# Layernorm statistics of y on another engine, and new orders, in a fused cross-attention and quantised FFN kernel

### What is the reference?

```python
# x, ctx_4096: (32, 128, 1024) f32; w_gate, w_up: (512, 1024); w_down: (1024, 512), all holding whole numbers
def xattn(query, key):
    a = einsum('bqd,bkd->bqk', query, key)
    return einsum('bqk,bkd->bqd', softmax(a), key)

def dynamic_quant(x, inv_smooth):
    xs = x * inv_smooth
    scale = maximum(max(abs(xs), axis=-1) / 127, 1e-8)
    return clip(round(xs / scale), -127, 127), scale

def ffn(x):                                   # x in bf16
    qg, sg = dynamic_quant(x, inv_gate); qu, su = dynamic_quant(x, inv_up)
    gate = qg @ w_gate.T * sg * s_wgate;  up = qu @ w_up.T * su * s_wup
    inter = clip(silu(gate) * up, -10, 10).astype(bf16)
    qi, si = dynamic_quant(inter, inv_inter)
    return qi @ w_down.T * si * s_wdown

x = x + xattn(layernorm(x), ctx_4096)         # this sum is y below
x = x + ffn(layernorm(x))
```

### What was edited?

The variance of y came from Square with an accumulator on ACT, after a mean from accumulators of the additions; it now comes from two `bn_stats` and a `bn_aggr` on DVE, and POOL adds the epsilon. Two of the rows of scales (`inv_inter`, `s_down`) are loaded to all partitions in place of being shuffled. Three steps `warm` of four products each, whose results nothing reads, stand in PE's list. All six checks of the weights are on ACT, one of them behind the last rounding, and on DVE `checks_summed` stands ahead of the last two scalings of the down product and `judged` between them. All five lists are new; the cut diff shows the ones of the loads, DVE and ACT, and both ends of PE's. POOL's new list has three roundings and six steps on single columns less, and one smoothing, two products `inter_made` and one addition more.

```diff
+SPARE = 4
...
 LOADS = """
-x0_half:0 x0_half:1 x:1 ctx_t:0 smooth_rows:0 other_rows:0 x:2 ctx:0 ctx_t:1 ctx_t:2 x:3 ctx:1 ctx:2 w_gate:0
-ctx_t:3 w_gate:1 ctx:3 w_up:0 w_up:1 w_down:0 w_down:1
+x0_half:0 x0_half:1 x:1 ctx_t:0 smooth_rows:0 other_rows:0 ctx:0 x:2 ctx_t:1 x:3 ctx:1 ctx_t:2 w_gate:0 ctx:2
+ctx_t:3 ctx:3 w_gate:1 w_up:0 w_up:1 w_down:0 inv_inter:0 w_down:1 s_down:0
 """
 LAST_HALVES = (0, 1)
 ADDED_BY_DMA = ()
...
 DVE_ORDER = """
-x_stats0:0 x_stats1:0 x_mean:0 x_stats1:1 x_stats0:1 x_mean:1 spread_inv_gate:0 row_max:0 exp_bias:0 x_stats1:2
-spread_inv_up:0 exp_inv:0 x_stats0:2 x_mean:2 y_made0:0 y_made1:0 y_mean:0 spread_s_down:0 row_max:1 exp_bias:1
-y_var:0 spread_s_gate:0 x_stats0:3 x_t_kept0:2 exp_inv:1 x_stats1:3 x_mean:3 y_made0:1 most_up:0 row_max:2
-exp_bias:2 scale_up:0 inverse_up:0 y_made1:1 y_mean:1 most_gate:0 spread_inv_inter:0 exp_inv:2 inverse_gate:0
-y_made0:2 y_made1:2 y_mean:2 spread_s_up:0 row_max:3 exp_bias:3 y_var:2 smoothed_up:1 most_gate:1 scale_gate:1
-inverse_gate:1 exp_inv:3 most_up:1 y_made1:3 scale_up:1 y_made0:3 y_mean:3 inverse_up:1 most_gate:2 gate_made:0
-scale_gate:2 inverse_gate:2 most_up:2 up_made:0 inverse_up:2 inter_made:0 inter_clipped:0 gate_made:1
-most_gate:3 scale_gate:3 inverse_gate:3 most_inter:0 up_made:1 most_up:3 inverse_inter:0 gate_made:2
-inverse_up:3 rounded_up:3 up_made:2 inter_made:2 inter_clipped:2 most_inter:1 scale_inter:1 inverse_inter:1
-gate_made:3 most_inter:2 scale_inter:2 inverse_inter:2 up_made:3 inter_made:3 inter_clipped:3 down_scaled0:0
-down_scaled1:0 most_inter:3 down_scaled0:1 inverse_inter:3 down_scaled1:1 down_scaled0:2 res_added1:1
-down_scaled1:2 down_scaled0:3 res_added1:2 down_scaled1:3 res_added1:3 checked:3 checks_summed:0 judged:0
+x_stats0:0 x_stats1:0 x_mean:0 x_stats0:1 x_stats1:1 x_mean:1 spread_inv_gate:0 spread_s_gate:0 row_max:0
+exp_bias:0 spread_inv_up:0 x_stats0:2 x_t_kept1:1 x_stats1:2 exp_inv:0 x_mean:2 y_made0:0 row_max:1 exp_bias:1
+y_stats0:0 y_made1:0 y_stats1:0 y_aggr:0 exp_inv:1 x_stats1:3 x_stats0:3 x_mean:3 y_made1:1 row_max:2 exp_bias:2
+y_stats1:1 y_made0:1 most_gate:0 y_stats0:1 exp_inv:2 y_aggr:1 y_made1:2 inverse_gate:0 most_up:0 row_max:3
+exp_bias:3 scale_up:0 y_stats1:2 inverse_up:0 y_made0:2 y_stats0:2 exp_inv:3 y_aggr:2 most_up:1 scale_up:1
+inverse_up:1 most_gate:1 scale_gate:1 inverse_gate:1 y_made1:3 gate_made:0 y_made0:3 y_stats1:3 y_stats0:3
+y_aggr:3 most_up:2 scale_up:2 inverse_up:2 most_gate:2 scale_gate:2 inverse_gate:2 spread_s_up:0 up_made:0
+gate_made:1 most_gate:3 scale_gate:3 inverse_gate:3 most_up:3 inter_clipped:0 scale_up:3 inverse_up:3 up_made:1
+most_inter:0 scale_inter:0 inverse_inter:0 rounded_inter:0 gate_made:2 q_kept_inter:0 up_made:2 most_inter:1
+down_scaled1:0 scale_inter:1 inverse_inter:1 inter_clipped:2 down_scaled0:0 rounded_inter:1 most_inter:2
+gate_made:3 scale_inter:2 inverse_inter:2 up_made:3 inter_made:3 inter_clipped:3 down_scaled0:1 down_scaled1:1
+most_inter:3 scale_inter:3 inverse_inter:3 down_scaled0:2 down_scaled1:2 q_kept_inter:3 res_added1:2
+checks_summed:0 down_scaled1:3 judged:0 down_scaled0:3 res_added0:3
 """
 ACT_ORDER = """
-x_centred:0 x_t_kept0:0 x_t_kept1:0 x_centred:1 exp_made:0 probs_t_kept:0 x_t_kept0:1 x_t_kept1:1 x_centred:2
-y_squared:0 exp_made:1 probs_t_kept:1 x_t_kept1:2 x_centred:3 exp_made:2 x_t_kept0:3 probs_t_kept:2 y_squared:1
-x_t_kept1:3 rounded_gate:0 y_squared:2 exp_made:3 probs_t_kept:3 q_kept_gate:0 q_kept_up:0 rounded_gate:1
-silu_loaded:0 y_squared:3 q_kept_gate:1 silu_made:0 rounded_gate:2 q_kept_up:1 rounded_up:2 q_kept_gate:2
-silu_made:1 rounded_gate:3 q_kept_up:2 q_kept_gate:3 silu_made:2 q_kept_inter:0 q_kept_up:3 checked:0
-silu_made:3 rounded_inter:2 q_kept_inter:1 checked:1 q_kept_inter:2 rounded_inter:3 q_kept_inter:3 checked:2
-checked:4 checked:5
+x_centred:0 x_t_kept0:0 x_t_kept1:0 x_centred:1 exp_made:0 probs_t_kept:0 x_t_kept0:1 x_centred:2 exp_made:1
+probs_t_kept:1 x_t_kept1:2 x_t_kept0:2 x_centred:3 exp_made:2 probs_t_kept:2 x_t_kept0:3 x_t_kept1:3 checked:0
+rounded_gate:0 exp_made:3 probs_t_kept:3 rounded_up:0 q_kept_gate:0 q_kept_up:0 rounded_up:1 rounded_gate:1
+silu_loaded:0 q_kept_gate:1 silu_made:0 q_kept_up:1 rounded_up:2 rounded_gate:2 q_kept_up:2 checked:1
+q_kept_gate:2 silu_made:1 rounded_gate:3 rounded_up:3 q_kept_gate:3 silu_made:2 checked:2 q_kept_up:3 checked:3
+q_kept_inter:1 silu_made:3 q_kept_inter:2 checked:4 rounded_inter:3 checked:5
 """
...
 PE_ORDER = """
-x_turned0:0 x_turned1:0 scored:0 x_turned1:1 x_turned0:1 probs_turned:0 attended0:0 attended1:0 scored:1
...
-q_turned_inter:3 lowered1:2 lowered0:3 lowered1:3 flag_summed:0
+x_turned0:0 x_turned1:0 warm:0 warm:1 scored:0 x_turned1:1 warm:2 probs_turned:0 x_turned0:1 attended0:0
+scored:1 attended1:0 x_turned1:2 probs_turned:1 x_turned0:2 attended1:1 scored:2 attended0:1 x_turned0:3
+probs_turned:2 x_turned1:3 attended1:2 scored:3 attended0:2 probs_turned:3 q_turned_gate:0 attended1:3
...
+q_turned_up:3 lowered1:0 lowered0:0 projected_gate:3 q_turned_inter:1 projected_up:3 lowered0:1 q_turned_inter:2
+lowered1:1 lowered0:2 lowered1:2 q_turned_inter:3 lowered1:3 flag_summed:0 lowered0:3
 """
...
+    REPEATED = ("inv_inter", "s_down")
...
-        y_sum, y_neg_mean, y_sq = column("y_sum", 2), column("y_neg_mean"), column("y_sq")
+        y_st, y_mv = column("y_st", 12), column("y_mv", 2)
...
-        def mean_y(eng, n):
-            t = n % TILES
-            eng.wait_ge(*made("y_made0", n))
-            eng.wait_ge(*made("y_made1", n))
-            eng.tensor_scalar(y_neg_mean[:, t, :], y_sum[:, t, 0:1], y_sum[:, t, 1:2], -1.0 / D,
-                              ALU.add, ALU.mult).then_inc(signal("y_mean", n), 1)
-
-        def var_y(eng, n):
-            t = n % TILES
-            eng.wait_ge(*made("y_squared", n))
-            eng.tensor_scalar(y_var[:, t, :], y_sq[:, t, :], 1.0 / D, LN_EPS,
-                              ALU.mult, ALU.add).then_inc(signal("y_var", n), 1)
-
...
             eng.wait_ge(*made("y_rstd", n))
-            eng.tensor_scalar(yb[:, t, :], ys[:, t, :], y_neg_mean[:, t, :], y_rstd[:, t, :],
-                              ALU.add, ALU.mult).then_inc(signal("y_normed", n), 1)
+            eng.tensor_scalar(yb[:, t, :], ys[:, t, :], y_mv[:, t, 0:1], y_rstd[:, t, :],
+                              ALU.subtract, ALU.mult).then_inc(signal("y_normed", n), 1)
...
-                eng.wait_ge(*made("spread_inv_inter", 0))
+                eng.wait_ge(row_in["inv_inter"], 16)
...
-                    sp.dma_start(other_all[0:P:QUADRANT, :],
-                                 other_rows.partition_broadcast(P // QUADRANT)).then_inc(rows_in["other"], 16)
+                    sp.dma_start(other_all[0:P:QUADRANT, 0:2 * I],
+                                 other_rows[:, 0:2 * I].partition_broadcast(P // QUADRANT)).then_inc(
+                                     rows_in["other"], 16)
+                if kind in REPEATED:
+                    lo, hi = ROWS[kind]
+                    sp.dma_start(other_all[:, lo:hi],
+                                 other_rows[:, lo:hi].partition_broadcast(P)).then_inc(row_in[kind], 16)
                 for which, weights in enumerate(("w_gate", "w_up", "w_down")):
...
-            pool.memset(other_all[:], 0.0).then_inc(rows_cleared["other"], 1)
+            pool.memset(other_all[:, 0:2 * I], 0.0).then_inc(rows_cleared["other"], 1)
...
-                pool.wait_ge(*made("y_var", n))
+                pool.wait_ge(*made("y_aggr", n))
+                pool.tensor_tensor(y_var[:, t, :], y_mv[:, t, 1:2], eps[:], ALU.add).then_inc(y_var_done, 1)
+                pool.wait_ge(y_var_done, n + 1)
                 pool.tensor_tensor(y_rstd[:, t, :], y_var[:, t, :], minus_half[:],
                                    ALU.pow).then_inc(signal("y_rstd", n), 1)
...
-            def square_y(n):
-
-                t = n % TILES
-                act.wait_ge(*made("y_mean", n))
-                act.activation(yb[:, t, :], ys[:, t, :], ACT.Square, bias=y_neg_mean[:, t, :],
-                               accum_out=y_sq[:, t, :]).then_inc(signal("y_squared", n), 1)
...
-                                         in1=xs[:, t, half(h)], op0=ALU.mult, op1=ALU.add,
-                                         accum_out=y_sum[:, t, h:h + 1]).then_inc(signal(f"y_made{h}", n), 1)
+                                         in1=xs[:, t, half(h)], op0=ALU.mult,
+                                         op1=ALU.add).then_inc(signal(f"y_made{h}", n), 1)
+
+            def stats_y(n, h):
+                t = n % TILES
+                dve.wait_ge(*made(f"y_made{h}", n))
+                dve.bn_stats(y_st[:, t, 6 * h:6 * h + 6], ys[:, t, half(h)]).then_inc(signal(f"y_stats{h}", n), 1)
+
+            def aggregate_y(n):
+                t = n % TILES
+                dve.wait_ge(*made("y_stats0", n))
+                dve.wait_ge(*made("y_stats1", n))
```

(46 more changed lines are left out.)

### Where does the old version spend its time?

One profiled execution on the slowest core, in us unless ns is written; L12 is line 12 of the kernel. 1 busy time (PEld: TensorE's weight loads), 2 busy tenths in 40 slices (PEclk: granted clock), 3 DMA queues, 4 the chain that ended last, 5 costly groups with the idle time before them and its releaser, 6 DMA issues.

```text
span 79.8 us, 1067 instructions; the slowest of 8 cores (77.1 to 79.8 us)
## 1 busy us (share of the span) xinstructions
PE 62.1 (78%) x318; PEld 38.3 (48%) x318; DVE 60.4 (76%) x127; ACT 48.0 (60%) x68; POOL 48.2 (60%) x56
## 2 busy tenths in 40 slices
PE   4998059979949979966999999969999999940000
PEld 4996059937828643953353555333643534300000
DVE  3960544597997899989999579998898998998100
ACT  6135250265665089657999963496796776999000
POOL 6822040004089997999999994999771499980000
PEclk9999955579988888888888888888888888888755
DMA  1998999999999999999983000000000000769200
GB/s 22 270 152 248 288 260 371 343 306 349 343 277 345 291 316 355 349 316 357 328 283 168 21 8 0 0 0 4 0 0 0 0 0 6 314 263 373 95 12 0
DMA packets 3479, 14.84 MB, mean 186 GB/s; under 512 B 392, under 2 KB 392, under 8 KB 2696
## 3 DMA queue, kind: packets, MB, share of 16 engines
q1 hardware_dynamic: 3472, 14.76, 57.2%
HBM read 12.66 MB, written 2.10 MB: 185 GB/s over the span
## 4 chain that ended last, share of the span: by engine, by line
PE 32%; POOL 18%; DVE 13%; ACT 11%; DMA 11%; issue 6%; SPq 2%; DVEq 0%; ACTq 0%; POOLq 0%
DMA contexts<-ctx_t 11%; POOL contexts L281 8%; ACT junk_act L539 8%; PE score_ps L758 7%; PE wide_ps L828 7%; POOL yb L273 4%; PE wide_ps L771 4%; POOL y_rstd L455 3%; DVE inter_b L307 3%; PE up_ps L813 3%; PE turn_ps L746 3%; PE score_ps L813 3%; PE gate_ps L813 3%; DVE most L611 2%; PE turn_ps L784 2%
## 5 line engine op out<-in xcount | busy, mean ns | idle before, releaser
L281 POOL TENSOR_TENSOR contexts<-yb,smooth_all 128x1024 f32<-128x1024 bf16 x7 | 14.9, 2147 | 0.3
L758 PE MATMUL score_ps<-contexts,xnt 128*128 128x128 f32 x64 | 10.3, 330 | 3.1 <-DMA contexts<-ctx_t 3.1
L758 PEld LDWEIGHTS score_ps<-contexts,xnt 128*128 128x128 f32 x64 | 10.0, 242 | 5.1 <-DMA contexts<-ctx_t 3.3
L771 PE MATMUL wide_ps<-contexts,probs_t 128*128 128x512 f32 x16 | 9.2, 694 | 1.4 <-ACT probs_t L500 1.4
L611 DVE TENSOR_REDUCE most<-contexts 128x1 f32<-128x1024 f32 x8 | 9.7, 1208 | 0.7 <-POOL contexts L281 0.7
L539 ACT ACTIVATE junk_act<-w_f 128x2048 bf16<-128x2048 uint16 x5 | 9.5, 1906 | 0.2
L828 PE MATMUL wide_ps<-w_f,qi_t 128*128 128x512 bf16 x32 | 9.3, 434 | 0.1
L813 PE MATMUL gate_ps<-w_f,q_gate_t 128*128 128x512 bf16 x32 | 9.1, 434 | 0.2 <-DVE gate L633 0.2
L481 ACT ACTIVATE ys<-xs,x_mv 128x1024 f32<-128x1024 f32 x4 | 4.6, 1148 | 6.3 <-DVE x_mv L578 6.2
L445 POOL TENSOR_TENSOR x_var<-x_mv,eps 128x1 f32<-128x1 f32 x4 | 0.8, 190 | 12.2 <-DVE x_mv L578 12.2
L572 DVE BATCH_NORM_STATS2 x_st<-xs 128x6 f32<-128x512 f32 x8 | 5.2, 673 | 3.7 <-DMA xs<-x 3.7
(11 more groups left out here) (81 smaller groups left out, 125.4 us busy)
## 6 DMA issues: line engine op xcount, KB each, us to landing
contexts<-ctx_t SPq DMA_DIRECT2D x4, 512.0 KB, 10.2
contexts<-ctx SPq DMA_DIRECT2D x4, 512.0 KB, 14.0
w_f<-w_gate SPq DMA_DIRECT2D x2, 1024.0 KB, 18.9
w_f<-w_up SPq DMA_DIRECT2D x2, 1024.0 KB, 25.1
w_f<-w_down SPq DMA_DIRECT2D x2, 1024.0 KB, 28.6
xs<-x SPq DMA_DIRECT2D x3, 512.0 KB, 8.2
out<-xs SPq DMA_DIRECT2D x3, 512.0 KB, 2.7
xs<-x SPq DMA_DIRECT2D x2, 256.0 KB, 2.8
```

Of the source, the lines that this page charges most:

```text
L281: eng.tensor_tensor(smooth[which][:, t, :], yb[:, t, :], inv[which], ALU.mult).then_inc(signal("smoothed_" + NAMES[which], n), 1)
L758: last = pe.matmul(scores, xnt[:, t, c, :], cts[:, t, c, :], start=(c == 0), stop=(c == DC - 1))
L771: pe.matmul(wide_ps[h][:], probs_t[:, t, :], cs[:, t, half(h)], start=True, stop=True).then_inc(signal(f"attended{h}", n), 1)
```

### What were the times without the change?

| what | us |
| --- | --- |
| time, median of 3 runs | 80.83 (80.79 to 81.18) |
| time of the profiled execution | 81.64 |
| its span on the slowest core | 79.8 (cores: 77.1 to 79.8) |
| busy: PE, DVE, ACT, POOL | 62.1, 60.4, 48.0, 48.2 |
| 256 KB stores of the last tile, issue to landing | 3.3 |

### What happened to the run time?

Run time went up by 11.2%.

The changed kernel takes 90.11 us (89.45 to 90.44), against 81.0 us before in the same comparison: a ratio of 1.112 (95% interval 1.104 to 1.121). The forecast was 77.3 us, faster. Times here are medians over all runs of a kernel, fast and slow together; of the last experiment two slow runs of four, 82.6 and 82.7 us, in which one core ran about 3 us longer than the others, are left out.

What follows compares the result with a forecast made beforehand. The prediction took the end to be set by the finish (wait for the verdict on the weights), the start (PE idle, then half clock) and the middle (latency per tile): 80.83 - 2.3 - 0.7 - 0.5 is 77.3 us, range 75.3 to 79.6.

Steps and rivals of the forecast that it cites:

- The prediction's term for the middle of the kernel: Middle: statistics on VectorE replace Square on ScalarE, latency per tile falls by half a microsecond, load stays; 0.5 us gained.
- VectorE as the limit in the middle: Between 17 and 46 us: strictly ordered VectorE delays attention and final scaling, losing 3 to 4 us, 81.5 us; slower 0.07.
- The start: First scores: spare products hold PE's clock while it waits, winning 1 to 1.5 us, about half passed on; 0.7 us counted.
- The finish: End: the verdict on the weights comes ahead of the last store, so the end hangs on that store; 2.3 us gained.
- The rest of the change: Middle: the orders and statistics of y, counted as 0.5 us gained.

Runs made afterwards that it cites:

- the last experiment: The whole change, but with GpSimd negating the mean of y first and the normalisation adding it: 80.09 and 80.24 us in the two runs that count.

### Why was the prediction wrong?

**The main cause: a subtraction in a two-operation instruction on GpSimd.** The change wrote the normalisation of y as (y - mean) * rstd where it had been (y + negated mean) * rstd. On GpSimd the 128x1024 instruction went from 1.19 us to 3.78 us. Four of them are 10.4 us, all on the chain. With that one word made an addition again in the changed kernel (the adding form below), it took 79.5 us and not 90.1 us; with that one word made a subtraction in the kernel before, it took 91.0 us and not 80.9 us. With the mean negated first and then added, which computes the same result as the change, it took 80.1 and 80.2 us. Tried pair by pair on the same operands, subtract-multiply took 3.79 us, subtract-add 3.80 us, multiply-subtract 3.78 us, and multiply-add 1.20 us.

The Trainium skill, "GPSIMD Engine Reference", section "Engine selection", has one-input elementwise work on this engine roughly at line rate, in a row that compares it with VectorE. The adding form agrees: it took 1.19 us for 1024 columns, and a reduction of 1024 columns on VectorE took 1.21 us; the subtracting one, 3.78 us, does not, and here the measurement decides.

**The step that failed.** The prediction's term for the middle of the kernel, 0.5 us gained, was added up from the squares, the statistics, the shuffles, a check, the steps for mean and variance and moved work. The rewritten normalisation on GpSimd is not in it: the term put its cost at nothing, without a reason, and it measured 10.4 us. The prediction also named VectorE alone as what could become the limit there. For the new pair of operations the profile before had no row: every two-operation instruction that GpSimd ran on a large tile before was an add-multiply, a multiply-add or a pair of min and max. An instruction form without a row is a term of unknown size, and this one stood on the chain of every tile.

**VectorE as the limit in the middle: wrong.** The prediction's worst case, 81.5 us, had VectorE as the engine that holds the middle. VectorE's load did not grow: 60.4 us busy before and 60.4 us in the changed kernel with the adding form. For most of the middle the chain is held by GpSimd. Even with the adding form it runs normalisations (1.2 us) and pairs of smoothings (4.25 us) back to back from 31 to 50 us, and the change had moved one more smoothing of 2.15 us to it, for two roundings of 1.1 us taken off. VectorE is close behind: with the adding form the chain is on it from 24.3 to 29.0 us, one of the new statistics (0.68 us) included, and between 22 and 54 us it is busy for 29.1 us where GpSimd is for 29.6 us. The statistics of y did shorten the way from the second half of y to the start of the inverse deviation of tile 0 from about 2.1 to 1.4 us, but for the later tiles the chain runs from one GpSimd instruction to the next and not through their statistics.

**The start: the faster scores as forecast, the gain not seen.** The prediction had spare products keep PE's clock up while PE waited for the first context, and gave them 0.7 us. They do hold the first scores near full speed: 1.95 us with them, 3.59 us without, on the slowest cores. But with the addition put back, the kernel took 79.5 us with spare products and 79.4 us without. Six runs of each tell the two apart to about 0.8 us, so no gain was measured and a small one is not excluded. What the forecast lacked is the difference between the cores. On seven cores the first scores ended by 12.5 us with the spare products. On the eighth, the slowest, the clock had fallen to 0.53 ahead of the spare products; these took 2.79 us and not 1.95 us and filled PE until 12.2 us, and the scores ended at 14.1 us, later than on any core of the kernel without them (13.8 us at most). The idle time of one trace (up to 10.93 us) was no fixed size either: without spare products the scores began between 9.6 and 10.1 us on the eight cores.

**The finish: the mechanism right, its sizes partly by luck.** The forecast was that a verdict on the weights written ahead of the last store takes the wait for it off the end, 2.3 us. It is worth 2.1 us, to about 0.8 us: the adding form took 79.5 us, and 81.6 us with the checks and the flag put late again. The flag is written at 71.31 us and the last store is issued from 73.61 us, so nothing waits for the verdict. But two sizes were off and cancelled. From the start of that issue to the end of the span the prediction had 5.2 to 6.2 us (0.9 of issue, 3.3 of landing, 1 to 2 of closing), and it took 3.9 us; and it kept the issue at 71.86 us, which with the adding form came at 73.61 us on the slowest core, where it came at 73.01 us with the late verdict.

**The rest of the change** was put at 0.5 us gained by the orders and the statistics. With the adding form and the late verdict the kernel took 81.6 us against 80.9 us before, so the remainder together (orders, statistics, repeated rows, spare products) costs 0.7 us instead, with an interval of 0.1 to 1.2 us. Which of these parts costs it was not separated.

### What carries over to other kernels?

Before an instruction is rewritten into an algebraically equal form, look for a row of exactly that form (engine, operations, types) in a profile; equal shape and equal count say nothing about its duration. On GpSimd keep a subtraction of a column out of wide two-operation instructions: negate the column once (0.16 us on the chain here) and add it, which gave some 10 us back. And when a kernel slows by a number that is count times the growth of one instruction (4 x 2.6 = 10.4 us), swap that instruction alone, in both directions, before anything else is suspected. Where the time is that of the slowest of eight cores, look at a gain on all of them: the one that sets the time can be the one that gets nothing.

### What did the runs show of the hardware?

A subtraction in either position of a GpSimd instruction with two column operands multiplies its duration by 3.2 (1.19 to 3.79 us on 128x1024, f32 to bf16), with a multiplication as its partner and in first place with an addition too. Whether a subtraction of two tiles or of constants is slow, and why these are, was not tried.

PE's clock in the middle did not set the time. Between 22 and 54 us, on the slowest cores, the granted clock was 0.81 before and 1.00 in the changed kernel with the adding form. The rows of that window (start and end us, length, busy us and count of PE, PEld, DVE, ACT and POOL, granted clock, DMA share, GB/s), first of the kernel before:

```profile
22.00:54.00 32.00, 28.28 (x152) 16.19 (x153) 28.78 (x61) 22.70 (x35) 29.10 (x27) 0.81 0.65 212
```

and of the changed kernel with the adding form:

```profile
22.00:54.00 32.00, 25.39 (x157) 13.89 (x156) 29.07 (x60) 25.11 (x33) 29.60 (x28) 1.00 0.70 235
```

PE did about as many products in 2.9 us less, and the kernel as a whole was only 1.4 us faster, less than the early verdict alone is worth: PE is not the engine that the middle waits for. With the late verdict the clock there was 1.00 as well, and the kernel took 81.6 us against 80.9 us. And of the kernel before, a run with all cores granted 0.79 to 0.83 over the whole span took 81.22 us, and one with 0.90 to 0.96 took 81.03 us. The clock of the middle was 1.00 without the spare products too, so they are not what raised it.
